# Windowed attention in a six-layer stack: outputs with the values stationary, probabilities normalised before the product, exponentials of an item kept together

**Trace summary.** The page is one execution under the profiler, slowest core; times in us unless marked ns, Lnnn a source line. Parts: engine busy times, 40 slices in busy tenths (PEclk is TensorE's granted clock), DMA queues, the critical chain, the costliest instruction groups (busy, mean ns, idle before and its releaser), DMA issues.

```text
span 534.7 us, 20761 instructions; the slowest of 8 cores (523.8 to 534.7 us)
## 1 busy us (share of the span) xinstructions
PE 419.0 (78%) x8841; PEld 320.1 (60%) x8841; DVE 365.9 (68%) x870; ACT 273.0 (51%) x825; POOL 271.5 (51%) x183
## 2 busy tenths in 40 slices
PE   3715989778599898888897689885998778887874
PEld 1501335567477677676686577764777667676663
DVE  5548772859757858868749578678576796858632
ACT  3310365645455565565545375555645566556524
POOL 6433001748618738648347448286272865546510
PEclk9967599899989899999879799999899999999768
DMA  7753003300300110300110301103002000000000
GB/s 166 166 99 103 1 2 101 100 3 5 120 3 2 42 42 4 120 5 9 36 40 3 120 3 44 41 4 120 2 25 61 3 3 4 3 2 3 2 2 11
DMA packets 19446, 21.71 MB, mean 41 GB/s; under 512 B 1333, under 2 KB 18020, under 8 KB 19236
## 3 DMA queue, kind: packets, MB, share of 16 engines
q1 hardware_dynamic: 19248, 19.74, 13.3%
q10 hardware_dynamic: 108, 0.66, 0.9%
HBM read 18.67 MB, written 0.52 MB: 36 GB/s over the span
## 4 chain that ended last, share of the span: by engine, by line
issue 36%; POOL 22%; PE 18%; DVE 17%; DMA 4%; ACT 2%; SPq 0%; POOLq 0%; DVEq 0%; ACTq 0%
PE PS L342 17%; POOL temps L1198 9%; POOL oT L1226 4%; POOL kr L1207 4%; POOL qr L1207 3%; DVE temps L932 3%; DVE qr L923 2%; POOL weights L1217 2%; DVE kr L923 2%; DVE mx L1151 2%; DMA kst<-oT 2%; DMA kst<-kst 1%; DVE temps L962 1%; DVE xf L1007 1%; DVE xf L1009 1%
## 5 line engine op out<-in xcount | busy, mean ns | idle before, releaser
L1198 POOL TENSOR_TENSOR temps<-temps,rot_sb 128x768 f32<-128x768 f32 (+5 forms) x48 | 95.4, 1998 | 101.8 <-ACT temps L693 101.8
L716 ACT ACTIVATE temps<-temps,low 128x64 f32<-128x64 f32 x256 | 85.6, 339 | 41.1 <-DVE low L965 41.0
L342 PE MATMUL PS<-V,temps 32*32 32x64 f32 x4064 | 73.6, 225 | 29.8 <-issue 19.3
L342 PEld LDWEIGHTS PS<-V,temps 32*32 32x32 f32 x4064 | 65.1, 111 | 42.6 <-issue 33.6
L342 PE MATMUL PS<-xa,slab 128*128 128x192 f32 (+5 forms) x384 | 73.1, 341 | 7.2 <-DVE ss_t L939 2.7
L693 ACT ACTIVATE temps<-PS,par_all 128x768 f32<-128x768 f32 (+5 forms) x48 | 41.9, 873 | 65.0 <-PE PS L342 60.8
L342 PEld LDWEIGHTS PS<-xa,slab 128*128 128x128 f32 x384 | 62.5, 197 | 13.0 <-issue 6.7
L1207 POOL TENSOR_TENSOR kr<-kr,temps 128x768 f32<-128x768 f32 (+5 forms) x24 | 41.9, 1747 | 40.0 <-DVE kr L923 31.1
L1226 POOL TENSOR_TENSOR oT<-oT,rd_row 128x384 f32<-128x384 f32 (+4 forms) x48 | 49.4, 1034 | 23.3 <-DVE oT L992 23.3
L1217 POOL TENSOR_TENSOR weights<-rk_row,rn 128x768 f32<-128x768 f32 (+4 forms) x24 | 31.9, 1331 | 37.3 <-DVE rk_row L951 37.3
L716 ACT ACTIVATION_READ_ACCUMULATOR temps<-temps,low 128x1 f32 x256 | 48.9, 191 | 0.0
(11 more groups left out here) (123 smaller groups left out, 692.2 us busy)
## 6 DMA issues: line engine op xcount, KB each, us to landing
slab<-qkv SPq DMA_DIRECT2D x6, 1536.0 KB, 9.4
wo_sb<-wo SPq DMA_DIRECT2D x6, 512.0 KB, 4.2
w_sb<-w SPq DMA_DIRECT2D x6, 341.0 KB
rot_sb<-rot SPq DMA_DIRECT2D x1, 896.0 KB, 14.0
kst<-kst SPq DMA_DIRECT2D x2, 384.0 KB
w_sb<-w SPq DMA_DIRECT2D x6, 128.0 KB
slab<-scr_q ACTq DMA_DIRECT2D x3, 216.0 KB
kst<-oT SPq DMA_DIRECT2D x3, 128.0 KB
```

What stands on the lines that cost most here:

```text
L342: return pe.matmul(o, l, r, start=start, stop=stop, **k)
L716: n = act.activation(seg, seg, ACT.Exp, bias=low[:, par, p, w:w + 1], scale=-1.0, accum_out=psums[:, par, p, w:w + 1])
L1198: pool.tensor_tensor((uq, uk)[t][:, :, 0:n], (qE, kE)[t][:, :, 0:n], rot_sb[:, 2 * t + 1:2 * t + 2, W * ka:W * e].broadcast_to([128, GP, n ...
```

**Old kernel.**

- median of 3 runs: 537.37 us (534.29 to 538.07)
- profiled execution: 536.5 us, span of its slowest core 534.7 us
- spans of the eight cores: 523.8 to 534.7 us
- granted TensorE clock, mean, slowest core: 0.925
- PE busy: 419.0 us (78%), 8841 matmuls
- PEld busy: 320.1 us (60%)
- DVE busy: 365.9 us (68%)
- ACT busy: 273.0 us (51%)
- POOL busy: 271.5 us (51%)
- chain that ended last: issue 36%, POOL 22%, PE 18%, DVE 17%, DMA 4%, ACT 2%

**Computes.**

```python
def local_attention(q, k, v):            # 16 heads of 64, windows of 32
    ...
    bk2, bv2 = look(bk), look(bv)         # the window before, and the own one
    ...
    sim = jnp.einsum('bhwie,bhwje->bhwij', bq, bk2) * QK_SCALE
    sim = jnp.where(mask, -jnp.finfo(sim.dtype).max, sim)
    attn = jax.nn.softmax(sim, -1)
    out = jnp.einsum('bhwij,bhwje->bhwie', attn, bv2)
    return out.reshape(b, h, n, d)

def attn_layer(x, Wqkv, qs, ksc, Wo):
    q, k, v = ...                         # x @ Wqkv, l2norm, scales, rotary
    out = local_attention(q, k, v)
    out = out.transpose(0, 2, 1, 3).reshape(b, n, INNER)
    return out @ Wo

for i in range(DEPTH):                    # 6 layers
    x = attn_layer(shift_tokens(x), ...) + x
    x = ffn_layer(shift_tokens(x), ...) + x
```

**Modification.** The outputs are now computed turned: the values of a window and head (32x64) are stationary and the turned P moves, for both windows that see these values in one product of up to 64 columns. The inverse sums are taken on DVE straight behind the exponentials of a half (r0, r1), POOL multiplies P by them (m0, m1), and DVE turns the normalised P. The outputs come out in the layout that the output projection reads, so that ScalarE copies both halves from PSUM in one instruction (T), and the next item's scores wait for this copy. The turning of the outputs and of the inverse sums on DVE goes away. Wo is loaded in eight pieces in a changed order of rows. The order of steps changes: on PE the second half of the outputs stands ahead of Qa and Qb in every slot, and on ScalarE both halves' exponentials of the odd slots stand in front of the q and k copies.

```diff
--- before.py
+++ after.py
@@ -58,22 +58,22 @@
 
 
 ORDER = dict(
-    PE=("O0a O0b Ka Kb O1a Qa Qb O1b S0 Ya S1 Yb Va C Z Vb A Na Nb",
+    PE=("O0a O0b Ka Kb O1a O1b Qa Qb S0 Ya S1 Yb Va C Z Vb A Na Nb",
         "O0a O0b O1a O1b H0 H1 H2 S0 D S1 U Qa Qb Ka Kb Va Vb Na Nb",
         "O0a O0b Ka Kb O1a O1b Qa Qb Z S0 S1 Ya Yb Va C Vb A Na Nb",
         "O0a O0b O1a O1b H0 H1 H2 S0 D S1 Qa Qb Ka Kb Va Vb Na Nb"),
     ACT=("E1 ce sk Z v L r",
-         "G g0 g1 g2 X E0 q sq k sk E1 v r k+ q+ sq+ E0+ E1+",
+         "G T g0 g1 g2 X E0 E1 q sq k sk v r k+ T+ q+ sq+ E0+ E1+",
          "ce sk v L r",
-         "G g0 g1 g2 X Z E0 q sq k sk E1 v r k+ q+ sq+ E0+"),
-    DVE=("T0 T1 w0 cq w1 hq y hk ck t0 t1 s s d d d d n n T0+ n n n n",
-         "T1 G0 G1 G2 w0 z w1 u cq hq t0 hk n n ck t1 s s n n n n",
-         "T0 T1 w0 cq w1 hq y hk ck t0 t1 s s d d d d n n T0+ n n n n",
-         "T1 G0 G1 G2 w0 z w1 cq hq t0 hk n n ck t1 s s n n n n"),
-    POOL=("n0 uq n1 uk jq jk n0+ W",
-          "uq uk jq n1 jk W n0+",
-          "uq n1 uk jk jq W n0+",
-          "uq uk jq jk W n1"))
+         "G T g0 g1 g2 X Z E0 E1 q sq k sk v r k+ T+ q+ sq+ E0+"),
+    DVE=("w0 cq w1 r0 hq y r1 hk ck t0 t1 d d d d n n n n n n",
+         "G0 G1 G2 w0 r0 z w1 u r1 cq t0 t1 hq hk n n ck n n n n",
+         "w0 cq w1 r0 hq y r1 hk ck t0 t1 d d d d n n n n n n",
+         "G0 G1 G2 w0 r0 z w1 r1 cq t0 t1 hq hk n n ck n n n n"),
+    POOL=("uq m0 uk m1 jq jk W",
+          "m0 m1 uq uk jq jk W",
+          "uq m0 uk m1 jk jq W",
+          "m0 m1 uq uk jq jk W"))
 
 
 def windows(part):
@@ -134,7 +134,6 @@
         qE, kE, uq, uk, sqq, sqk = (temps[:, n].rearrange("p (k t) -> p k t", k=GP) for n in range(6))
         P, Pt = [temps[:, 6 + n] for n in range(2)], [temps[:, 8 + n] for n in range(2)]
         oT = sb("oT", [128, 2, 2, 2 * MAXT])
-        rd_row = sb("rd_row", [128, 2, 2, MAXW, 32])
         ss_t = sb("ss_t", [128, MAXW, 32])
         rn = sb("rn", [128, 2, 4, MAXW])
         root_a, root_t = sb("root_a", [128, 4 * MAXW]), sb("root_t", [128, 4 * MAXW])
@@ -205,9 +204,9 @@
         q_mm, k_mm, v_mm, q_ev, k_ev, v_ev = (sem(n) for n in ("q_mm", "k_mm", "v_mm", "q_ev", "k_ev", "v_ev"))
         sq_ok, cos_ok, u_ok, sh_ok, r_ok = (sems(n) for n in ("sq_ok", "cos_ok", "u_ok", "sh_ok", "r_ok"))
         ss_mm, ss_tr, rs, rk_ok = (sem(n) for n in ("ss_mm", "ss_tr", "rs", "rk_ok"))
-        s_mm, w_ok, x_ok, low_ok, e_ok, ps_ok, d_ok, pt_ok = (
-            sem(n) for n in ("s_mm", "w_ok", "x_ok", "low_ok", "e_ok", "ps_ok", "d_ok", "pt_ok"))
-        o_mm, o_ev, on_ok, rr_ok, y_mm, y_add = (sem(n) for n in ("o_mm", "o_ev", "on_ok", "rr_ok", "y_mm", "y_add"))
+        s_mm, w_ok, x_ok, low_ok, e_ok, d_ok, p_ok, pt_ok = (
+            sem(n) for n in ("s_mm", "w_ok", "x_ok", "low_ok", "e_ok", "d_ok", "p_ok", "pt_ok"))
+        o_mm, o_ev, y_mm, y_add = (sem(n) for n in ("o_mm", "o_ev", "y_mm", "y_add"))
         c_mm, c_sq, var_mm, var_ln, var_ex, vr, xn_ok, hb_mm, hb_ok = (
             sem(n) for n in ("c_mm", "c_sq", "var_mm", "var_ln", "var_ex", "vr", "xn_ok", "hb_mm", "hb_ok"))
         ss_ln, ss_ex, mean_ok = (sem(n) for n in ("ss_ln", "ss_ex", "mean_ok"))
@@ -288,7 +287,11 @@
                     projections(layer)
                 if layer >= 2:
                     sp.wait_ge(y_mm, 2 * layer - 2)
-                sp.dma_start(wo_sb[:, k], wo[PAIRS * layer:PAIRS * layer + PAIRS].rearrange("k p c -> p k c")).then_inc(ld_wo[k], 16)
+                for r in range(4):
+                    for pp in range(2):
+                        q = 2 * pp + r // 2
+                        sp.dma_start(wo_sb[32 * r:32 * r + 32, k, pp:PAIRS:2],
+                                     wo[PAIRS * layer + r % 2:PAIRS * layer + PAIRS:2, 32 * q:32 * q + 32].rearrange("k p c -> p k c")).then_inc(ld_wo[k], 16)
                 if layer >= 2:
                     sp.wait_ge(z_mm, 2 * layer - 2)
                 sp.dma_start(w1_sb[:, k], w1[layer]).then_inc(ld_w[k], 16)
@@ -416,7 +419,7 @@
 
             def scores(i, p):
                 part, g, par, ka, qa, e = place(i)
-                need(pe, o_ev, 2 * i - 1 + p)
+                need(pe, o_ev, i)
                 r = slice(32 * p, 32 * p + 32)
                 mm(bank(4 + p)[:, 0:64 * (e - qa)], ident4[r, :], mask_sb[r, 64 * qa:64 * e])
                 for t in range(2):
@@ -433,21 +436,20 @@
                 o.then_inc(s_mm, 1)
 
             def outputs(i, p, second):
+
                 part, g, par, ka, qa, e = place(i)
                 if p == 0:
                     pe.wait_ge(v_ev, i + 1)
                 pe.wait_ge(pt_ok, 2 * i + p + 1)
                 nq = e - qa
-                out2 = bank(4 + p)[:, 0:64 * nq].rearrange("p (h t) -> p h t", h=2)
-                for w in halves(qa, e, second):
-                    front = not (w == ka and part % 2 == 0)
-                    for half in range(0 if front else 1, 2):
-                        c = 64 * (nq * p + w - qa) + 32 * half
-                        for q in range(4):
-                            r = slice(32 * q, 32 * q + 32)
-                            o = mm(out2[r, :, W * (w - qa):W * (w - qa) + W], Pt[par][r, c:c + 32],
-                                   V[g][r, w - 1 + half, 64 * p:64 * p + 64].rearrange("p (h c) -> p h c", h=2),
-                                   start=half == 0 or not front, stop=half == 1)
+                first = qa if qa == ka and part % 2 == 0 else qa - 1
+                for u in halves(first, e, second):
+                    a, b = max(u, qa), min(u + 2, e)
+                    c = 64 * (nq * p + a - qa) + (32 if a == u else 0)
+                    for q in range(4):
+                        r, m, k = slice(32 * q, 32 * q + 32), 64 * (q % 2), MAXT * p
+                        o = mm(bank(4 + q // 2)[m:m + 64, k + W * (a - qa):k + W * (b - qa)], V[g][r, u, 64 * p:64 * p + 64],
+                               Pt[par][r, c:c + 32 * (b - a)], start=p == 0 and u == first, stop=True, skip_group_check=True)
                 if second:
                     o.then_inc(o_mm, 1)
 
@@ -455,14 +457,14 @@
                 _, qa, e = windows(part)
                 n, layer = (e - qa) * W, part // 2
                 if part % 2 == 0:
-                    pe.wait_ge(ld_wo[layer % 2], 16 * (layer // 2) + 16)
+                    pe.wait_ge(ld_wo[layer % 2], 128 * (layer // 2) + 128)
                 need(pe, h_ok[2], part)
                 pe.wait_ge(hb_ok, 2 * (part // 2) + 2)
                 if part == 0:
                     pe.wait_ge(a_out, 1)
                 for k in range(4 * half, 4 * half + 4):
                     if k % 2 == 0:
-                        pe.wait_ge(on_ok, 4 * part + k // 2 + 1)
+                        pe.wait_ge(o_ev, 2 * part + k // 4 + 1)
                     o = mm(bF[0][:, 0:n], wo_sb[:, layer % 2, k, :], oT[:, k // 4, k // 2 % 2, n * (k % 2):n * (k % 2) + n],
                            start=k == 0, stop=k == PAIRS - 1)
                 if half:
@@ -710,12 +712,20 @@
                 _, _, par, _, qa, e = place(i)
                 nq = e - qa
                 act.wait_ge(low_ok, 2 * i + p + 1)
-                need(act, d_ok, i - 1)
+                need(act, d_ok, 2 * i - 3 + p)
                 for w in range(nq):
                     seg = P[par][:, 64 * (nq * p + w):64 * (nq * p + w) + 64]
                     n = act.activation(seg, seg, ACT.Exp, bias=low[:, par, p, w:w + 1], scale=-1.0,
                                        accum_out=psums[:, par, p, w:w + 1])
                 n.then_inc(e_ok, 1)
+
+            def turned(i):
+                part, g, _, _, qa, e = place(i)
+                n = (e - qa) * W
+                act.wait_ge(o_mm, 2 * i + 2)
+                need(act, y_mm, part)
+                copy(oT[:, g, :, 0:2 * n].rearrange("p h (k t) -> p h k t", k=2),
+                     bS.rearrange("p (k h t) -> p h k t", k=2, h=2)[:, :, :, 0:n]).then_inc(o_ev, 1)
 
             def result(i):
                 if i == 0:
@@ -770,7 +780,7 @@
                                bias=hbias[0:m, part // 2 % 2, 1, j:j + 1]).then_inc(g_ok[j], 1)
 
             steps = dict(q=(project, 1, 0), sq=(squares, 1, 0), k=(project, 1, 1), sk=(squares, 1, 1), v=(value, 1),
-                         E0=(exps, 0, 0), E1=(exps, 0, 1), r=(roots, 1), Z=(result, 0))
+                         E0=(exps, 0, 0), E1=(exps, 0, 1), T=(turned, -1), r=(roots, 1), Z=(result, 0))
             begin = dict(ce=(centred,), L=(deviations,))
             end = dict(G=(gelu_table,), X=(exp_table_again,), g0=(gelu, 0), g1=(gelu, 1), g2=(gelu, 2))
 
@@ -964,32 +974,19 @@
                 v.wait_ge(x_ok, 2 * i + p + 1)
                 v.tensor_reduce(low[:, par, p, 0:nq], mine, AX.X, ALU.min).then_inc(low_ok, 1)
 
+            def inverse_sum(i, p):
+                _, _, par, _, qa, e = place(i)
+                nq = e - qa
+                v.wait_ge(e_ok, 2 * i + p + 1)
+                need(v, p_ok, 2 * i - 3 + p)
```

(43 more changed lines are left out.)

**Effect.**

| | before | after |
|---|---|---|
| median | 537.72 us (534.29 to 553.15, 4 runs) | 554.88 us (553.69 to 555.16, 4 runs) |
| spans of the cores, profiled execution | 523.8 to 534.7 us | 545.8 to 552.5 us |
| granted TensorE clock, mean of a core | 0.909 to 0.934 | 0.850 to 0.874 |
| matmuls | 8841 | 7177 |
| the 12 even slots, slowest core | 214.6 us, 24 at half clock | 209.3 us, 20 at half clock |

What follows compares the result with a forecast made beforehand. No engine was taken as full: PE is busiest, and alternating waits of PE, POOL and ScalarE's copies set about 36 us per two-item part. Terms -9 - 8 - 3 + 8 = -12 us gave 525 us, range 508 to 542 us.

Steps and rivals of the forecast that it cites:

- DVE's small reciprocals are slack, minus 3 us: On DVE: losing 24.3 us of turning and the turning of the sums, against 48 small reciprocals, is mostly slack; perhaps 3 us gained.
- the q copy starts late, 8 us: Odd slots: q copy waits behind six exponentials, POOL's sine product behind two normalisations; 2.4 us late, 0.7 counted per part, 8 us lost.
- The rival of the forecast: Rotary work's late start goes whole into every part, 12 times 2.4 or 29 us, making about 555 us; slower had 0.21.
- TensorE's work gets shorter, 9 us on the path: Output matmuls on PE fall from 4064 to about 2400, 8 to 30 us less; half of about 18 us is on the path.
- The output projection no longer waits: Output projection on PE no longer waits for POOL's oT; about 0.7 us comes back in each of 12 parts, 8 us.
- The copy of the outputs on ScalarE: ScalarE gains 24 copies of about 0.8 us each, taken as hidden, so nothing was counted for them.

**Why the prediction was wrong.**

**The outcome.** The forecast was 525 us, from 508 to 542; measured were 554.88 us, against 537.72 before (ratio 1.0345, 1.0278 to 1.0412).

**The main cause, and the step that failed, "DVE's small reciprocals are slack, minus 3 us": a tiny reciprocal stands ahead of the residual add in DVE's order.** The forecast let DVE lose the turning of the outputs against 48 small reciprocals and counted 3 us of gain; the place of the reciprocals in DVE's order it did not look at. The change put the reciprocal of the first half's sums (r0, 0.18 us) between the first weighing and the feed-forward residual add (z) in each odd slot (a slot is the stretch from one item's scores to the next item's; the odd ones hold the feed-forward layer). The reciprocal waits for ScalarE's last exponential of that half; DVE takes its instructions in the order given; and the next item's Q and K products on TensorE read what the add writes. By the Trainium skill, page "TensorE: Matmul & The Clock Gate", section "Architectural detail: the array is 16× 32×32, not 1× 128×128", ScalarE's and VectorE's queues are strictly first in, first out; the timeline agrees: in the odd slot of part 1 (the second of the 12 parts) the feed-forward product that the add reads had ended at 153.16 us, the reciprocal began at 155.12 after 2.16 us of idle time, and the add at 155.34. In that slot, at full clock in both traces, the add started 2.59 us behind the scores before and 4.74 us after, and the Q products 4.03 and 6.17 us. That wait, put alone into the kernel before, made it 558.25 us against 535.98, ratio 1.0375 (1.0194 to 1.0556, from two executions): as large as the whole slowdown. With the reciprocal moved behind the add in the changed kernel, nothing else touched, it took 545.38 us, 9.5 less; the mean span of the eight cores went from 549.1 to 532.9 us, where it was 528.7 before the change. Part of what the wait costs is the half clock (1.2 GHz instead of 2.4) that comes with it: with the wait put in alone the odd slots were 17 us longer in the mean of the cores, but only 7 us for nine of the eleven where they ran wholly at full clock. The forecast read the order of ScalarE and POOL step by step and treated DVE as an engine that only loses work. Its busy time did fall (365.9 to 344.8 us), but its idle time now lay ahead of work that others need.

**Step "the q copy starts late, 8 us": the right direction, the wrong releaser and price.** The forecast laid the delay to the exponentials that stand in front of the copies and to the two normalisations on POOL. With the exponentials back behind the copies, and the reciprocal still ahead of the add, the kernel took 555.69 us, as slow as ever. With the reciprocal behind the add, the same reordering of ScalarE, DVE and POOL gave 6.4 us (545.38 to 538.98 us), and 3.4 us in the mean span of the cores. So it was about the size named or less, and hidden behind a longer wait for the same copies. The rival of the forecast had 555 us, the time that was measured, by POOL's late start in each part, at 29 us. That its number fits is luck: POOL's sine product did start late (11.27 us behind the scores for 5.96 in one slot), but the cause was in the main the wait of the add, as moving the second normalisation back behind the rotary work, with the exponentials, gave nothing by itself.

**Step "TensorE's work gets shorter, 9 us on the path": the work did, the time did not, and the clock has a large part in that.** The output matmuls fell from 73.6 to 46.3 us at 19 ns each, at the cheap end of what was named. Yet TensorE's busy time fell by 2.2 us only (419.0 to 416.8), and its mean granted clock from 0.925 to 0.863 on the slowest core. The trace grants either 2.4 or 1.2 GHz. In the first 11 odd slots 76 us were at 1.2 GHz, against 11 before, and products of the same shape as before took up to twice as long there (48 products of one half's scores 1.50 us for 0.87). In the odd slot of part 6 TensorE was busy for 4.82 of the 8 us ahead of the scores, against 6.62 before, and then ran at a mean of 0.55 of full clock for 8 us, against 1.00. The Trainium skill, page "TensorE: Matmul & The Clock Gate", section "What's actually happening", says that the default state of the array's clock is the throttled one and that activity releases it; the trace agrees, with 6.62 against 4.82 us busy and a clock of 1.00 against 0.55 behind. With both orders mended (the reciprocal behind the add, and the second half's exponentials behind the copies) the kernel took 538.98 us (ratio 1.0034). With eight useless matmuls more in each part, placed in the wait ahead of the third feed-forward product, it took 528.55 us (ratio 0.9874, 0.9824 to 0.9923), 14 us of the odd slots at half clock instead of 61. By the ratios that is about 9 us, most of what had kept the mended kernel from the 525 us of the forecast. Where odd slots ran wholly at full clock in the filled kernel and in the one before the change, ten of them together were 7 us shorter in the filled one. Within one execution of the kernel with only the reciprocal moved, the core with 28 us of half clock in its odd slots had a span of 523.6 us and the core with 91 us one of 544.0. So the clock costs time in the mended kernels; how much of the changed kernel's own 17 us it carries by itself stays open, as waits and clock go together there.

**What is not the cause: the number of output matmuls alone.** With the products cut to 32 columns, 4064 again, in the mended order, the odd slots' half clock fell (29 us for 61), but 66 us of half clock stood in the even slots, for 21, and the kernel took 557.1 us. The added products themselves cost some 6 us in the odd slots at full clock; the even slots grew only where they had half clock, and why it moved there stays open.

**Steps that held in direction.** The output projection no longer waits: its matmuls had 11.1 us of idle time ahead of them, 11.0 of it by POOL, and now none. The forecast counted 8 us for this; the even slots, where it stands, together took 209.3 us for 214.6, so that 5 us came, with all else that changed in them. The copy of the outputs on ScalarE cost 17.7 us of its time and held up the scores by 1.0 us in the whole trace, so it was rightly taken as hidden. With both orders mended and TensorE filled, the kernel with the new form of the outputs took 528.55 us, 1.3% less than the kernel before on the same chip (534.55 us).

**What to carry to other kernels.**

When a change adds a small instruction to an in-order engine, ask what it waits for and what stands behind it, not what it costs: 0.18 us of reciprocal held back by about 2 us, in the slots read here, an add that the next products needed, and moving it by two places gave 9.5 us back. Go through the whole order of every engine that the change touches, the one that is relieved of work too. And when a change makes TensorE's work lighter, read the granted clock in the stretch behind the lighter one before counting the saving. Read it on every core too: the slowest core can be the one with the most half clock, and hide what an edit did on the others.

**What the runs showed of the hardware.**

Eight matmuls in each part whose results are not used (1.68 us in part 6, in a wait of 2.12 us) made a kernel faster: the ratio to before went from 1.0034 to 0.9874, with the granted clock behind the stretch in part 6 going from 0.79 to 1.00. A product with 32x64 values stationary took 19 ns in the mean whether up to 64 or 32 columns moved (46.3 us over 2400 and 77.5 us over 4064), so cutting it to half the columns saved nothing for one. Half clock cost time in some stretches and none in others: 28 and 91 us of it in the odd slots of two cores of one execution went with 191.4 and 210.9 us for these slots, while 21 and 72 us in the even slots of two cores of another went with 209.2 and 209.4 us.
